# Late constants of GpSimd, ternary weight transposes and identity transposes in other places of a fused attention and feed-forward kernel

**Trace summary.** How to read it: one execution, slowest core, us unless ns; L and a number is a source line. 1 busy time by engine, 2 the same in 40 slices (tenths; PEclk the granted TensorE clock), 3 DMA queues, 4 the chain that set the end, 5 groups by cost and what they waited for, 6 DMA issues and landing times.

```text
span 260.3 us, 6528 instructions
## 1 busy us (share of the span) xinstructions
PE 216.1 (83%) x2455; PEld 117.8 (45%) x2455; DVE 163.5 (63%) x523; ACT 194.1 (75%) x282; POOL 90.4 (35%) x196
## 2 busy tenths in 40 slices
PE   5965875999877977798897989999987789759890
PEld 3953242443233323344554334324455565647780
DVE  1786397156209813789959882511378989988845
ACT  4226888399999999898879999998787564575441
POOL 8810376302151115865900186100265130701200
PEclk9998599599999999999999999999999999999997
DMA  6507016100000170100161010000001100020011
GB/s 167 155 15 191 0 42 147 37 3 0 0 3 0 35 169 0 29 16 3 42 142 25 0 39 3 1 3 0 3 13 30 43 4 4 25 57 3 0 45 40
DMA packets 12352, 9.95 MB, mean 38 GB/s; under 512 B 3648, under 2 KB 9280, under 8 KB 12320
## 3 DMA queue, kind: packets, MB, share of 16 engines
q1 hardware_dynamic: 11728, 9.18, 14.6%
q10 hardware_dynamic: 592, 0.34, 0.5%
HBM read 2.09 MB, written 1.05 MB: 12 GB/s over the span
## 4 chain that ended last, share of the span: by engine, by line
PE 55%; ACT 15%; DVE 13%; issue 10%; POOL 3%; DMA 2%; SPq 1%; ACTq 1%; DVEq 0%
PE ps L1059 19%; ACT probs L663 13%; PE ps L1027 8%; PE ps L1155 5%; PE ps L1147 5%; PE ps L1066 4%; PE ps L1138 3%; PE ps L1123 3%; PE ps L1019 3%; PE ps L1055 2%; POOL probs L534 2%; DMA q_stack<-turned_q 1%; DMA w_raw_g<-in_L_attn_g_wq 1%; DVE acc_t L751 1%; PE ps L1011 1%
## 5 line engine op out<-in xcount | busy, mean ns | idle before, releaser
L663 ACT ACTIVATE probs<-ps 128x1024 f32<-128x1024 f32 x160 | 153.0, 1030 | 26.1 <-PE ps L1027 16.2
L534 POOL TENSOR_SCALAR_AFFINE_SELECT probs<-probs 128x256 f32<-128x256 f32 (+1 forms) x112 | 50.5, 469 | 81.3 <-ACT probs L663 80.3
L1059 PE MATMUL ps<-probs,v_even 128*32 128x512 f32 (+3 forms) x384 | 41.0, 515 | 9.5 <-POOL probs L534 5.4
L1027 PE MATMUL ps<-q_stack,k_stack_g 32*128 32x512 f32 (+3 forms) x384 | 37.9, 427 | 7.6 <-ACT probs L663 5.6
L1059 PE MATMUL ps<-probs,v_odd 128*32 128x512 f32 (+3 forms) x384 | 40.7, 512 | 2.1 <-POOL probs L534 1.6
L1027 PEld LDWEIGHTS ps<-q_stack,k_stack_g 32*128 32x128 f32 x384 | 17.3, 192 | 48.5 <-ACT probs L663 41.5
L808 DVE COPY v_raw<-ps 128x64 f32<-128x64 f32 x16 | 3.5, 221 | 27.7 <-PE ps L1123 27.7
L1059 PEld LDWEIGHTS ps<-probs,v_even 128*32 128x32 f32 x384 | 9.3, 111 | 21.7 <-ACT probs L663 13.7
L1059 PEld LDWEIGHTS ps<-probs,v_odd 128*32 128x32 f32 x384 | 10.2, 111 | 15.8 <-issue 9.9
L1155 PEld LDWEIGHTS ps<-w2q,h_t 128*128 128x128 f32 x128 | 15.3, 191 | 3.8 <-issue 2.9
L1155 PE MATMUL ps<-w2q,h_t 128*128 128x128 f32 x128 | 16.7, 280 | 0.2 <-ACT h_t L619 0.2
(11 more groups left out here) (129 smaller groups left out, 341.9 us busy)
## 6 DMA issues: line engine op xcount, KB each, us to landing
q_stack<-turned_q SPq DMA_DIRECT2D x30, 128.0 KB, 2.4
x<-in_L_attn_hidden SPq DMA_DIRECT2D x4, 256.0 KB, 4.1
k_stack_g<-turned_k SPq DMA_DIRECT2D x8, 128.0 KB, 2.4
v_shift<-v_turn SPq DMA_DIRECT2D x3, 192.0 KB, 2.4
out<-x SPq DMA_DIRECT2D x2, 256.0 KB, 2.5
out<-x SPq DMA_DIRECT2D x4, 128.0 KB, 1.8
w1n<-in_L_ffn_W SPq DMA_DIRECT2D x1, 256.0 KB, 2.8
w2n<-in_L_ffn_W SPq DMA_DIRECT2D x1, 256.0 KB, 3.0
```

The costliest lines, as they stand in the source:

```text
L534: ins = nc.gpsimd.affine_select(out=blk, in_=blk, compare_op=ALU.is_ge, fill=0.0, base=0, pattern=[[0, len(run)], [1, P]], channel_multipl ...
L663: nc.scalar.activation(probs[step % RING][:, :, :], ps[:, bank:bank + 2, :], ACT.Exp, scale=SCALE)\
L1027: ins = nc.tensor.matmul(ps[:, banks[g], at:at + width], k[rows[g], kt * P:(kt + 1) * P], q[rows[g], 2 * unit.part + h, q0:q0 + width], st ...
L1059: ins = nc.tensor.matmul(ps[rows, unit.bank, q0:q0 + width], (v_even, v_odd)[h][b][:, kt, g, :], p[:, g % 2, at:at + width], start=first a ...
```

**Old kernel.**

- time, median of 3 runs: 263.12 us
- the profiled execution: time, span: 262.02 us, 260.3 us
- busy over the span: TensorE, VectorE, ScalarE, GpSimd: 216.1, 163.5, 194.1, 90.4 us
- mean of one exponential (160), of one mask instruction (112): 1030 ns, 469 ns
- ScalarE busy in 26-33, 33-40, 40-50, 50-60 us: 5.81, 6.02, 6.20, 7.85 us
- ScalarE busy in 60-80, 80-110 us: 19.55, 29.25 us
- granted TensorE clock in 20-26, 26-33, 33-40, 40-50, 50-60 us: 0.88, 0.62, 1.00, 0.75, 0.91
- GpSimd: the second batch's value constants and `LC`: 3.62 to 12.9 us

**Task.**

```python
# x: [2, 1024, 128] f32
a = x + merge_heads(sdpa(q, k, v, causal)) @ g_wo      # global: q, k, v from rmsnorm(x, norm1_w); k and v by a latent of 32
b = a + merge_heads(sdpa(q, k, v, band_of_32)) @ l_wo  # local: q, k, v from rmsnorm(a, norm2_w)
# both: 16 query heads, 4 key heads, head width 8, rope, then q and k normalised per head
x = layernorm(x + b)
g1, g2 = mean(|W1|), mean(|W2|)
q1, q2 = clip(round(W1 / (g1 + 1e-5)), -1, 1), clip(round(W2 / (g2 + 1e-5)), -1, 1)   # ternary, 512x128 and 128x512
out = layernorm(x + relu(x @ q1.T + b1) @ q2.T + b2)
```

**Patch.** The value constants of batch 1 leave the start of GpSimd's program and join `LC`, which now stands behind the last of the 20 masks of chunk 0 instead of ahead of the first value scaling. `I.4` becomes `I.8`, and `I.2` is added ahead of the first projection `P0.G0`. On TensorE `GM` comes two fills later and `T1`, `T2` follow the projections of G2; on VectorE `T1E` and `T2E`, which read their results, stand behind `R1.G2`. Two constants and the list of fills are written a second time with the same content.

```diff
     "pe": """
-        I.4 WD X.G0 WU P0.G0 P1.G0 X.G1 D.23 K.G0 Q0.G0 Q1.G0 P0.G1 P1.G1 D.4 s s a s a s a s K.G1 a s Q0.G1 s a Q1.G1 a s GM
-        a s a s T1 a s T2 a s X.G2 a s a W.L0 s a s P0.G2 a s a s P1.G2 a s a s X.L0 a s a s a s a s P0.L0 a s P1.L0 a s s a a
+        I.8 WD X.G0 WU I.2 P0.G0 P1.G0 X.G1 D.23 K.G0 Q0.G0 Q1.G0 P0.G1 P1.G1 D.4 s s a s a s a s K.G1 a s Q0.G1 s a Q1.G1 a s
+        a s a s GM a s a s X.G2 a s a W.L0 s a s P0.G2 a s a s P1.G2 a s T1 a s T2 X.L0 a s a s a s a s P0.L0 a s P1.L0 a s s a a
     "dve": """
-        Q1E.G1 TW T1E T2E u T.L0 WE.L0 M.L0 R0.G2 R1.G2 R0.L0 N1.G2 R1.L0 u N2.G2 N3.G2 N4.G2 KE.G2 M.G3 Q0E.G2 Q1E.G2 N1.L0
+        Q1E.G1 TW u T.L0 WE.L0 M.L0 R0.G2 R1.G2 T1E T2E R0.L0 N1.G2 R1.L0 u N2.G2 N3.G2 N4.G2 KE.G2 M.G3 Q0E.G2 Q1E.G2 N1.L0
     "pool": """
-        LC VS.G0 m m m m m m m m VS.G1 m m m m m m m m m m m m XA.L0 m m m m m m m m m m VS.G2 m m m m m m m m m VS.L0 m m m m
+        VS.G0 m m m m m m m m VS.G1 m m m m m m m m m m m m LC XA.L0 m m m m m m m m m m VS.G2 m m m m m m m m m VS.L0 m m m m
...
-            for b in range(BATCH):
+            nc.gpsimd.memset(ones[:, :], 1.0).then_inc(consts, 1)
+
+            def global_values(b):
                 for v in (v_even, v_odd):
                     ins = nc.gpsimd.memset(v[b][:, :, :, :], 0.0)
                 link(ins)
                 for v, col in ((v_even, HD), (v_odd, 2 * HD + HD)):
-                    ins = nc.gpsimd.memset(v[b][:, :, :, col:col + 1], 1.0)
-                if b == 0:
-                    nc.gpsimd.memset(ones[:, :], 1.0).then_inc(consts, 1)
+                    nc.gpsimd.memset(v[b][:, :, :, col:col + 1], 1.0)
+
+            global_values(0)
...
                 if kind == "LC":
+                    global_values(1)
                     local_constants()
```

More of the change, by code:

```diff
@@ L77 @@
 }
+FILL_UNITS = """
+    c0p0 c0p0 c0p0 c0p0 c0p0 c0p1 c0p1 c0p1 c0p1 c0p1 c1p0 c1p0 c1p0 c1p0 c1p0 c1p0 c1p0 c1p0 c1p0 c1p0 c1p0 c1p0 c1p0
+    c1p1 c1p1 c1p1 c1p1 c1p1 c1p1 c1p1 c1p1 c1p1 c1p1 c1p1 c1p1 c1p1 c2p0 c2p0 c2p0 c2p0 c2p0 c2p1 c2p1 c2p1 c2p1 c2p1
+    l0t0 l0t1 c3p0 c3p0 c3p0 c3p0 c3p0 c3p0 c3p0 c3p0 c3p0 c3p0 c3p0 c3p0 c3p0 c3p1 c3p1 c3p1 c3p1 c3p1 c3p1 c3p1 c3p1
+    c3p1 c3p1 c3p1 c3p1 c3p1 l1t0 l1t1 l2t0 l2t1 l3t0 l3t1
+    """
+LAST_WIDE = 75
+STACK_SLOT = {"G0": 0, "G1": 1, "L0": 2, "G2": 0, "L1": 3, "G3": 1, "L2": 2, "L3": 3}
 FILL_UNITS = """
```

**Estimate beforehand.** Two stretches before the exponentials fill ScalarE, chunk 0's preparation and the fills up to 53 us, were taken to set when everything after starts. 1.4 + 0.9 + 1.6 + 0.4 - 0.7 = 3.6 us, from 263.1 to 259.5 us, range 256.8 to 262.0.

**Outcome.** Change in run time: -0.56%.

The changed kernel took 261.82 us (median of 18 runs, 259.33 to 265.69), the kernel before beside it 263.18 us (median of 18, 260.51 to 268.49). The ratio is 0.9944, 95% interval 0.9916 to 0.9972: faster by 1.5 us, with an interval of 0.7 to 2.2 us. The profiled execution took 261.61 us with a span of 259.9 us.

The account below looks back on a forecast made before the run.

Parts of the forecast that it names:

- Scaling held by GpSimd, 0.9 us: Before the first scores: VectorE's four-column scaling takes 1.06 us beside GpSimd's late constants, 0.17 later; emptying GpSimd wins 0.9 us.
- Identity transposes keep TensorE's clock up for the first projections, 0.8 us: Chunk 0's start: six more identity transposes close TensorE's gaps, putting the first four projections at full clock, 0.8 us won.
- The 0.3 us that they were to cost: At the start: the added identity transposes, 0.28 us each, put the down-projection transpose back by 0.3 us.
- Four masks held by VectorE's thresholds, 0.9 us: Fills up to 53 us: four masks took 2.75 us, 1.9 at the page's mean; moving the thresholds behind them wins 0.9 us.
- Weight transposes out of that stretch, 1.6 us: Fills: two groups of four weight transposes, 1.04 and 0.60 us, leave the chain for a ScalarE-limited stretch, winning 1.6 us.
- part of the clock's loss, 0.4 us: Value matmuls behind the mask wait: a shorter wait may keep the clock up, half of the first group's 0.9 us counted.
- the three terms together: The fills' wins: masks 0.9 us, weight transposes 1.6 us, clock 0.4 us.
- Constants overlap thresholds and normalisation, 0.7 us lost: Fills: about 9 us of GpSimd constants now overlap the thresholds and the normalisation of chunk 0's heads, 0.7 us lost.
- Late transposes cost nothing because ScalarE is the limit: Weight transposes moved to where ScalarE is the limit: their 1.6 us counted as won, no cost set against it there.

**Why the prediction came out with the right sign and less than half the size.**

The prediction was 259.5 us, 3.6 us faster. Measured were 261.82 us and a gain of 1.5 us (0.7 to 2.2). The main cause of the gap is a term that was left out: the feed-forward weight transposes were moved into the stretch where ScalarE is the limit, the 1.6 us that they take were counted as won, and nothing was set against them there. They cost 1.81 us. From ScalarE's copy of chunk 2's transposes to that for the first local chunk the kernel before took 20.18 us, and so did the version with only the constants and identity transposes moved; the five versions with the transposes late and directly ahead of the local chunk's took 21.97 to 22.00 us. With one fill put between the second transposes and the next user of their PSUM bank it took 20.55 us. The whole kernel then took 0.9918 of the kernel before (0.9885 to 0.9951), 2.2 us gained instead of 1.5; these two intervals overlap, so the cost is shown in the stretch and is likely, not shown, in the whole time.

Point by point:

- **Scaling held by GpSimd, 0.9 us: right in mechanism, sized nearly right.** VectorE's four-column scaling went from 1.06 to 0.17 us. GpSimd's memset behind it (timeline of GpSimd in the kernel before) explains the length:

```profile
11.52 0.94 POOL L507 MEMSET v_own<- 128x1024 f32 x1
```

  The scaling began at 11.42 and ended at 12.48 us, the memset at 12.46 us, though the scaling's record starts 0.10 us ahead of the memset's. This agrees with the Trainium skill, SBUF — State Buffer, Terms, by which the port pair that VectorE and GpSimd share is held for a whole instruction and the other engine waits it out. In one trace with the constants early, in which the projections ran fast, the scaling came at 10.47 us, 0.83 us ahead of that memset, and took 0.17 us. The keys' DMA was issued at 17.03 to 17.11 us in four traces with late constants, against 17.93 us: up to 0.9 us won, 0.57 us in the changed kernel's own trace, where a weight load came 0.3 us late. The version with only the constants and identity transposes moved took 0.9957 of the kernel before, 1.1 us less (0.3 to 1.9).
- **Identity transposes keep TensorE's clock up for the first projections, 0.8 us: not so in most traces.** Half the difference between projections at 2.90 and at 1.47 us is 0.7 us, so the term was also a little large. With ten of them the eight projections took 2.90 us in four traces of five and 1.54 us in one; without them 2.90 us in three of three. The 0.3 us that they were to cost did not appear: the first projection started at 5.81 to 6.10 us with them, 6.35 us where a weight load came late, and at 6.03 to 6.08 us without. The Trainium skill, TensorE: Matmul & The Clock Gate, What's actually happening, calls the monitor's window free-running, independent of the kernel's start; the one early switch among five is compatible with that and does not show it.
- **Four masks held by VectorE's thresholds, 0.9 us: right.** TensorE waited 2.25 us before and 1.33 us after. In the kernel before:

```profile
45.55 1.94 PE L1059 MATMUL ps<-probs,v_even 128*32 128x384 f32 x16 [2.25 <-POOL probs L534]
```

  With the changed kernel's thresholds alone put back it waited 2.27 us, and the stretch from the first read of an accumulator to ScalarE's copy of chunk 2's transposes grew by 0.77 us. The overlap moved rather than went: the next two masks, now beside the thresholds, took 1.84 us, against 0.64 and 0.63 us before.
- **Weight transposes out of that stretch, 1.6 us, and part of the clock's loss, 0.4 us: right in direction, too small.** The stretch shrank from 16.68 to 13.42 us, by 3.26 us, against 2.9 us in the three terms together. Without the 0.77 us of the thresholds that is 2.5 us, for the transposes, 1.64 us in the chain, and for the lower clock, at which two groups of values took 1.94 us each before and 1.07 us after; no run separates the two. How often the clock falls there was not measured. It fell in both traces with early transposes. With them late it stayed up in five of six, and in one the granted clock of 47 to 50 us was 0.50.
- **Constants overlap thresholds and normalisation, 0.7 us lost: not there.** With the constants at the start or late the same stretch took 13.43 and 13.42 us. VectorE's three longest threshold operations took 1.00, 0.85 and 0.75 us in both; the one that lost was GpSimd, whose first late memset took 1.22 instead of 0.95 us.
- **Late transposes cost nothing because ScalarE is the limit: the step that failed.** The prediction took the stretch's limit for its slack. In 60 to 80 us of the kernel before ScalarE was busy for 19.55 us, but TensorE, which fills its PSUM banks, was busy for 17.60 us. The two groups take 1.2 us, and the second one stood directly ahead of another use of the same bank, so TensorE stopped for 0.78 us until VectorE had copied it. Together that ate the slack, and ScalarE ran dry for 1.52 us.

Sum of what the stretches show: 0.6 to 0.9 at the start, 3.26 in the fills, less 1.81: 2.0 to 2.4 us, above the measured median of 1.5 us and around the upper end of its interval. For the medians the difference is not explained term by term. For the two traces it is. The first scores come 5.34 to 5.52 us behind the issue of the keys' DMA in five traces and 6.14 to 6.26 us in three, whatever the kernel, and the changed kernel's trace has the late kind, where that of before has the early one. So up to the local chunk's copy the changed kernel's trace won 0.57 us at the start, lost 0.78 us to the late landing and 0.04 us up to the first accumulator, won 3.26 us and lost 1.81 us: 1.20 us ahead. Behind it, it lost 0.8 us. There TensorE waits 1.10 us for a query stack:

```profile
134.64 0.51 PE L1039 MATMUL ps<-q_stack,k_stack_g 32*128 32x512 f32 x4 [1.10 <-DMA q_stack<-turned_q]
```

For these reasons the two profiled spans, 260.3 and 259.9 us, differ by only 0.4 us. The late wait is not one of the ternary part: four of the eight traces have it, 0.97 to 1.66 us, the version with only the start changed among them (1.63 us), and the kernel before does not. The last stretch, from the local chunk's copy to the end, took 184.3 to 187.9 us in the eight traces, a spread wider than what the change is worth.

**What to carry to other kernels.**

An engine at 98% busy hides work only up to the slack of the engine that feeds it: before work is moved onto the feeder, add the feeder's own busy time and look at what stands next in the same buffer, since a filler placed directly ahead of that buffer's next user costs the reader's copy too. When an execution varies by more than the change is worth, compare the same stretch between the same two events in several traces: here such a stretch agreed within 0.03 us over five versions, where executions of one kernel differed by several us. Ask of each hold between engines what the other engine does in that microsecond: the same scaling took 1.06 us beside a memset of 0.94 us, and 0.17 us where it came 0.83 us ahead of that memset.

**What the runs showed of the hardware that had not been expected.**

- At the start the projections ran at half speed while the granted clock of the stretch stood at 1.00 (0 to 6 and 6 to 13 us): eight projections took 2.90 us and, warm, 1.47 us. There the durations tell the level, and the granted clock does not.
- The first scores, which wait for the query stacks' DMA, come in one of two ways, about 0.8 us apart, with the same issue order. In the three late traces the two stacks issued from ScalarE landed 3.0 us after issue, in the five early ones 2.6 to 2.7 us (medians).
- Behind the two longest of the late waits for a query stack (1.66 and 1.63 us) TensorE's granted clock fell to 0.59 and 0.69 in 137 to 140 us; behind those of 1.10 and 0.97 us it stayed at 1.00.
- A TensorE wait of 2.25 us ahead of the eighth fill was followed by the lower clock in the kernel before and in the version with only the start changed (2.27 us), and a wait of 2.27 us at the same fill was not in the version with only the thresholds put back.
